# A transformer layer with mixture of experts: token rows scattered to a region per expert, routing in two rounds, expert weights split during attention

**Profiler page.** One profiled execution on the slowest core, in us unless ns is written; L12 is line 12 of the kernel. 1 busy time (PEld: TensorE's weight loads), 2 busy tenths in 40 slices (PEclk: granted clock), 3 DMA queues, 4 the chain that ended last, 5 costly groups with the idle time before them and its releaser, 6 DMA issues.

```text
span 1019.8 us, 25625 instructions
## 1 busy us (share of the span) xinstructions
PE 947.8 (93%) x10378; PEld 798.0 (78%) x10378; DVE 734.7 (72%) x1711; ACT 702.9 (69%) x848; POOL 766.7 (75%) x486
## 2 busy tenths in 40 slices
PE   7899999999999999999999999999999876388995
PEld 6568888888888888888888888888888754277884
DVE  4978796787868787978787787869782255856762
ACT  4048878887887878788878877887889854233440
POOL 1538878887887889788878887887889926667771
PEclk8769999999999999999999999999999978689997
DMA  3330304030312213030304031221300041011113
GB/s 101 83 73 13 84 1 93 3 84 4 89 29 58 60 34 85 1 93 1 84 3 92 12 74 29 65 57 29 69 17 24 24 129 44 1 39 49 44 36 128
DMA packets 32388, 51.95 MB, mean 51 GB/s; under 512 B 7280, under 2 KB 16756, under 8 KB 31248
## 3 DMA queue, kind: packets, MB, share of 16 engines
q1 hardware_dynamic: 29776, 46.11, 18.6%
q0 software_dynamic: 2496, 4.21, 1.4%
HBM read 12.86 MB, written 4.65 MB: 17 GB/s over the span
## 4 chain that ended last, share of the span: by engine, by line
PE 75%; POOL 8%; DVE 6%; issue 5%; DMA 3%; ACT 2%; SPq 0%; POOLq 0%; DVEq 0%
PE bg L1113 14%; PE st L1147 12%; PE st L1148 12%; PE pv L1172 6%; PE pv L1174 6%; PE pv L1176 6%; POOL p_lo L525 3%; PE bg L1052 3%; PE bg L1103 3%; PE bg L1053 2%; PE bg L1054 2%; PE st L1152 2%; POOL v_parts L568 2%; POOL y_dram L575 1%; DMA v_parts<-xn_dram,source 1%
## 5 line engine op out<-in xcount | busy, mean ns | idle before, releaser
L525 POOL TENSOR_TENSOR p_lo<-prob,p_hi 128x1024 f16<-128x1024 f32 x320 | 617.0, 1946 | 144.9 <-ACT p_hi L646 143.3
L645 ACT ACTIVATE prob<-st,p_bias 128x1024 f32<-128x1024 f32 x320 | 330.3, 1032 | 126.7 <-PE st L1148 100.6
L646 ACT ACTIVATE p_hi<-st,p_bias 128x1024 f16<-128x1024 f32 x320 | 328.3, 1026 | 0.0
L810 DVE TENSOR_REDUCE row_max<-bg 128x1 f32<-128x512 f32 x384 | 255.6, 686 | 16.0 <-PE bg L1113 11.0
L1147 PE MATMUL st<-big 128*128 128x512 f32 (+3 forms) x640 | 245.9, 384 | 2.1 <-ACT p_hi L646 1.2
L1113 PE MATMUL bg<-big 128*128 128x512 f32 (+3 forms) x640 | 240.9, 408 | 2.9 <-DVE v_parts L800 2.1
L1172 PEld LDWEIGHTS pv<-v_parts,p_hi 128*128 128x128 f16 x2176 | 197.4, 96 | 58.3 <-issue 39.5
L1172 PE MATMUL pv<-v_parts,p_hi 128*128 128x65 f16 x2176 | 236.0, 194 | 2.2 <-POOL p_lo L525 2.2
L1148 PE MATMUL st<-big 65*128 65x512 f32 (+3 forms) x640 | 235.7, 368 | 0.0
L1174 PE MATMUL pv<-v_parts,p_hi 128*128 128x64 f16 x2176 | 233.5, 195 | 0.0
L1176 PE MATMUL pv<-v_parts,p_lo 128*128 128x65 f16 x2176 | 231.7, 192 | 0.0
(11 more groups left out here) (218 smaller groups left out, 1275.1 us busy)
## 6 DMA issues: line engine op xcount, KB each, us to landing
big<-big SPq DMA_DIRECT2D x192, 128.0 KB, 2.3
big<-big SPq DMA_DIRECT2D x16, 512.0 KB, 4.3
big<-y_dram SPq DMA_DIRECT2D x4, 512.0 KB, 5.5
v_parts<-ffn_w SPq DMA_DIRECT2D x5, 352.0 KB, 3.2
w_raw<-qkv_w SPq DMA_DIRECT2D x8, 192.0 KB, 2.3
res<-x_t SPq DMA_DIRECT2D x4, 256.0 KB, 4.3
xn_dram<-attn SPq DMA_DIRECT2D x4, 256.0 KB, 2.3
out_t<-res SPq DMA_DIRECT2D x4, 256.0 KB, 2.3
```

The costliest lines, as they stand in the source:

```text
L525: nc.gpsimd.tensor_tensor(o, a, b, ALU.subtract).then_inc(p_lo_ready, 1)
L645: nc.scalar.activation(o32, src, ACT.Exp, bias=p_bias[:], scale=D ** -0.5)
L646: nc.scalar.activation(o16, src, ACT.Exp, bias=p_bias[:], scale=D ** -0.5).then_inc(exp_done, 1)
L810: nc.vector.tensor_reduce(row_max[:, t, c:c + 1], bank, AX_X, ALU.max).then_inc(bg_drained, 1)
```

**Timings so far.**

| | before |
|---|---|
| time, median of 3 (us) | 1023.76 (1021.32 to 1025.22) |
| profiled execution: its own time / span (us) | 1021.51 / 1019.8 |
| PE busy (TensorE) | 947.8 us, 93% |
| DVE busy (VectorE) | 734.7 us, 72% |
| ACT busy (ScalarE) | 702.9 us, 69% |
| POOL busy (GpSimd) | 766.7 us, 75% |
| mean granted TensorE clock | 0.951 |
| DMA | 51.95 MB in 32388 packets |

**Computes.**

```python
def attn(x):                                  # 1 x 2048 x 128
    qkv = einsum('bse,ehd->bshd', x, qkv_w) + qkv_b
    q, k, v = split(qkv, 3, axis=-1)
    logits = where(causal, einsum('bqhd,bkhd->bhqk', q, k) / sqrt(64), large_negative)
    return einsum('bqhd,hde->bqe', softmax(logits) @ v, out_w) + out_b

def ffn(x):
    shared = (silu(x @ shared_gate.T) * (x @ shared_up.T)) @ shared_down.T
    probs = softmax(x @ gate_w.T)             # 2048 x 8
    topw, topi = top_k(probs, 2);  topw /= topw.sum(-1)
    # an expert's output is added with its weight for the tokens that chose it
    return shared + sum(expert_e(x) * comb[:, e] for e in range(8))

x = x + attn(layernorm(x))
x = x + ffn(layernorm(x))
```

**Patch.** Tokens are routed in two rounds of 1024. The first round's routing runs during the last head and right behind it, the second within the shared expert's steps. Instead of building lists and gathering by index, GpSimd scatters each normalised row (130 words: the row, its result index and its weight) to a region of DRAM per expert, 32 scatters of 128 rows for each round, and SyncE loads whole tiles of 128 consecutive rows from an address that it reads into a register. The regions are filled beforehand with rows of zero, in eight transfers during attention. Nine tiles (EARLY) come from the first round alone. The experts' weights are split during attention, two pieces a head, stored to DRAM, and read back whole at the end. The low parts of the shared hidden values move from GpSimd to VectorE. A tile's result is multiplied by its weight as it leaves PSUM (ScalarE and VectorE), and the 64 matmuls of the output become VectorE additions in row layout.

```diff
-HRING, SRING = 4, 2
-FLAG = 3
+HRING, SRING = 2, 2
+FLAG = 2
 TILES = T * 2 // P + EXPERTS - 1
+EARLY = (T - EXPERTS * (P - 1) + P - 1) // P
 EW = 2 * 2 * F + 2 * FC * P
-XRING, YRING, AHEAD = 4, 4, 2
+XRING, YRING, AHEAD = 8, 12, 2
 SKIP = 8192
+ROW = P + 2
+DUMP = 32
+CAP_ROWS = EXPERTS * T + DUMP * P
+RSQRT_SEED = 0x5F376908
+RSQRT_STEPS = (1.5008789, 1.5000006)
+FILLS = 8
...
-TAIL = [("att_t", PAIRS - 1, 3), ("att_y", PAIRS - 1, 3)]
+TAIL = [("ranks", 0), ("att_t", PAIRS - 1, 3), ("att_y", PAIRS - 1, 3), ("turn", 2), ("turn", 3), ("rows_t", 2),
+        ("rows_t", 3), ("base", 0), ("logits", 1), ("base", 1), ("ranks", 1), ("base", 2), ("base", 3)]
+STAGED = [(e, j) for e in range(EXPERTS) for j in range(3)]
+STAGE_FROM = 1
...
+                if h >= STAGE_FROM + 1:
+                    staging(2 * (h - 1 - STAGE_FROM))
+                    staging(2 * (h - 1 - STAGE_FROM) + 1)
+                if 2 <= h < 2 + FILLS:
+                    k = h - 2
+                    n = CAP_ROWS // P // FILLS
+                    sp.wait_ge(fill_ready, 3)
+                    sp.dma_start(row_dram.rearrange("(f n p) c -> f p n c", f=FILLS, p=P)[k],
+                                 fill[:].rearrange("p (o c) -> p o c", o=1).broadcast_to([P, n, ROW])).then_inc(filled, 16)
...
+            def staging(k):
+
+                if k > len(STAGED):
+                    return
+                if k:
+                    e, j = STAGED[k - 1]
+                    w = stage_width(j)
+                    sp.wait_ge(stage_lo_ready, k)
+                    for low, source in enumerate((stage_hi, stage_lo)):
+                        sp.dma_start(part_place(e, j, low), part_shape(source[:, 0:w].bitcast(F32), j)
+                                     ).then_inc(stage_stored, 16)
+                if k < len(STAGED):
+                    e, j = STAGED[k]
+                    sp.dma_start(stage_raw[:, 0:stage_width(j)], ffn_w[e, :, j * FC * P:j * FC * P + stage_width(j)]
+                                 ).then_inc(stage_landed, 16)
...
+                sp.dma_start(experts[:, e, :].bitcast(F32), part_dram[e, :, :]).then_inc(e_landed[e], 16)
...
+            for i in range(TILES):
+                if i == 0:
+                    sp.wait_ge(table_ready, 1)
+                    sp.wait_ge(x_scattered[0], 16 * NT)
+                if i == EARLY:
+                    sp.wait_ge(table_ready, 2)
+                    sp.wait_ge(x_scattered[1], 16 * NT)
+                if i >= XRING:
+                    j = i - XRING
+                    sp.wait_ge(y_stored[j % YRING], 16 * (j // YRING + 1))
+                row = sp.value_load(tile_row[0:1, i:i + 1], min_val=0, max_val=CAP_ROWS - P)
+                sp.dma_start(gathered[i % XRING], row_dram[bass.ds(row, P), :]).then_inc(x_gathered[i % XRING], 16)
...
-            def hidden_lo(q):
-                pool.wait_ge(h_hi_ready, q + 1)
-                wait(pool, down_done, q - HRING + 1)
-                nc.gpsimd.tensor_tensor(h_lo[q % HRING], h32[q % HRING], h_hi[q % HRING], ALU.subtract
-                                        ).then_inc(h_lo_ready, 1)
...
-            def gather(i):
-                wait(pool, t_x_ready, i - XRING + 1)
-                nc.gpsimd.indirect_dma_start(
-                    out=gathered[i % XRING], out_offset=None, in_=xn_dram[:, :],
-                    in_offset=bass.IndirectOffsetOnAxis(ap=source[:, i:i + 1], axis=0),
-                    bounds_check=T - 1, oob_is_err=False).then_inc(x_gathered[i % XRING], 16)
+            def scatter_rows(g):
+                pool.wait_ge(places_ready, g + 1)
+                pool.wait_ge(rows_ready, 3 * 2 * (g + 1))
+                for t in range(8 * g, 8 * g + 8):
+                    for r in range(2):
+                        source = attn[:, t, :] if r == 0 else second[t // 4][:, t % 4, :]
+                        nc.gpsimd.indirect_dma_start(
+                            out=row_dram[:, :], out_offset=bass.IndirectOffsetOnAxis(ap=place_u[:, r, t:t + 1], axis=0),
+                            in_=source, in_offset=None, bounds_check=CAP_ROWS - 1, oob_is_err=False
+                            ).then_inc(x_scattered[g], 16)
+            def scatter_y(i):
                 pool.wait_ge(t_y_ready, i + 1)
                 nc.gpsimd.indirect_dma_start(
-                    out=y_dram[:, :], out_offset=bass.IndirectOffsetOnAxis(ap=target[:, i:i + 1], axis=0),
+                    out=y_dram[:, :],
+                    out_offset=bass.IndirectOffsetOnAxis(ap=gathered[i % XRING][:, P:P + 1].bitcast(U32), axis=0),
                     in_=t_y[i % YRING], in_offset=None,
                     bounds_check=2 * T - 1, oob_is_err=False).then_inc(y_stored[i % YRING], 16)
...
+            pool.wait_ge(filled, 16 * FILLS)
+            for g in range(2):
+                scatter_rows(g)
             for i in range(TILES):
-                if i + XRING + AHEAD < TILES:
...
+            def tile_y_low(i):
+                act.wait_ge(t_down_done, i + 1)
+                wait(act, t_y_ready, i - 1)
+                nc.scalar.activation(t_y_low[i % 2], t_y_bank[:, P:2 * P], ACT.Copy,
+                                     scale=gathered[i % XRING][:, P + 1:P + 2]).then_inc(t_y_low_ready, 1)
...
+                    if h == H - 1 and n == 17:
+                        router_exps(0)
+                    if n in STAGE_SLOTS and 0 <= 2 * (h - STAGE_FROM) < len(STAGED):
+                        stage_high(2 * (h - STAGE_FROM) + STAGE_SLOTS.index(n))
...
+            def places(g, bank):
+                t = tiles_of(g)
+                ranks = bank[:, 0:8 * EXPERTS].rearrange("p (t e) -> p t e", e=EXPERTS)
+                nc.vector.tensor_copy(count_now, bank[:, 8 * EXPERTS:9 * EXPERTS])
+                nc.vector.tensor_tensor(
+                    slot_at[:, t], ranks, region[:, 0:EXPERTS].rearrange("p (o e) -> p o e", o=1).broadcast_to(
+                        [P, 8, EXPERTS]), ALU.add).then_inc(bg_drained, 1)
+                dve.wait_ge(bg_drained, drained(("ranks", g)))
+                for r in range(2):
+                    own(nc.vector.tensor_tensor(hot_slot[:, r, t], hot[:, r, t], slot_at[:, t], ALU.mult))
+                own(nc.vector.tensor_reduce(place[:, :, t], hot_slot[:, :, t], AX_X, ALU.add))
+                nc.vector.tensor_copy(place_u[:, :, t], place[:, :, t]).then_inc(places_ready, 1)
...
+            def early_table():
+                tiles_counted(ALU.is_ge, 1)
+                running_ends()
+                own(nc.vector.tensor_scalar(gap[:, 0:EXPERTS], first_tile, -1.0, None, ALU.mult))
+                own(nc.vector.tensor_scalar(taken, first_tile, -1.0, float(EARLY), ALU.mult, ALU.add))
+                own(nc.vector.scalar_tensor_tensor(out=taken, in0=taken, scalar=0.0, in1=n_tiles, op0=ALU.max, op1=ALU.min))
+                table(0, EARLY)
+            def late_table():
+                dve.wait_ge(table_ready, 1)
+                tiles_counted(ALU.is_gt, 0)
+                own(nc.vector.tensor_tensor(n_tiles, n_tiles, taken, ALU.subtract))
+                running_ends()
+                own(nc.vector.tensor_tensor(gap[:, 0:EXPERTS], taken, first_tile, ALU.subtract))
+                table(EARLY, TILES - EARLY)
...
+            for q in range(STEPS):
+                hidden(q)
+                if q:
+                    hidden_lo(q - 1)
+                if q == 0:
+                    background_task(("att_t", PAIRS - 1, 3))
+                if q == 1:
+                    background_task(("att_y", PAIRS - 1, 3))
                 if q == 2:
-                    router_logits()
+                    background_task(("turn", 2))
+                    background_task(("turn", 3))
+                if q == 3:
+                    inverse_deviation(1)
+                    normal_rows(2)
+                    normal_rows(3)
                 if q == 4:
-                    router_top()
+                    background_task(("rows_t", 2))
                 if q == 5:
-                    router_at()
+                    background_task(("rows_t", 3))
+                    second_copy(2)
+                    second_copy(3)
                 if q == 6:
-                    router_weights()
-                    base(0)
+                    background_task(("base", 0))
+                    background_task(("logits", 1))
                 if q == 7:
-                    copy_counts()
+                    early_table()
+                if q == 8:
+                    background_task(("base", 1))
+                    router_top(1)
                 if q == 9:
-                    places()
-                    base(1)
-                if q == 10:
-                    dve.wait_ge(e_lo_ready, 12)
-                    tile_lists()
-            lane_lists()
-            expert_table()
-            base(2)
-            base(3)
-            copy_lists()
+                    router_weights(1)
+                    background_task(("ranks", 1))
```

(214 more changed lines are left out.)

520 lines of the change are left out of this document (216 added, 304 removed).

**Forecast.** Attention was taken as bound by TensorE, the tiles by GpSimd's indirect transfers. 17 us from the tiles, plus 3 from the output, minus 3 for attention and the longer last head, gave 17 us less: 1007 us, range 990 to 1030.

**Outcome.** Faster: a run takes 2.4% less time than it did.

| | before | after |
|---|---|---|
| time, median (us) | 1024.21 (1021.32 to 1025.22) | 999.67 (997.93 to 1005.68) |
| ratio, 95% interval | | 0.9764 (0.9738 to 0.979) |
| span of the profiled execution (us) | 1019.8 | 997.8 |
| PE / DVE / ACT / POOL busy (us) | 947.8 / 734.7 / 702.9 / 766.7 | 935.9 / 741.6 / 713.4 / 729.9 |
| DMA | 51.95 MB, 32388 packets | 82.03 MB, 70103 packets |

A forecast was written before the change was run, and what follows sets the result against it.

The forecast's parts named there:

- GpSimd no longer paces the tiles: Tile stage: GpSimd's two indirect transfers a tile, 2.6 us, set the pace; with gathers on SyncE about 2.15 us a tile.
- Attention is unchanged within some 3 us: Attention: bound by TensorE; splits and fills go to engines and queues with 17% or more to spare, so unchanged within 3 us.
- the strongest way to a slower kernel: Attention: eight fills delay the next head's one-row transfer by 5 us in each of eight heads, about 1047 us; slower 0.15.
- attention with its longer last head at 3 us more: Attention and last head: 3 us lost in the sum; the first round's places come at about 822 us.
- 64 row scatters, 84 us: Before the first result scatter: GpSimd issues 64 row scatters at 1.31 us, 84 us, ending near 864 and 907.
- idle 15 us of TensorE before the ninth tile: Tiles: after eight tiles TensorE idles some 15 us, as the ninth needs a buffer the first result scatter frees; starts near 913.
- The early tiles begin near 875: Start of the tiles: the first eight tiles begin near 875 us and have run by about 907.
- near 984 us: End of the tiles: after 31 tiles x 2.15 = 67 us the last result scatter leaves near 984 instead of 1001, 17 us earlier.
- The output gains four additions, less 3 us: Output stage of 19 us: loses matmuls of 8.8 us but gains four additions, 3 us less.

**Why the prediction was right, and where its steps were not.**

The time came out at 999.67 us against 1007 forecast in a range of 990 to 1030. The main cause was named, and two wrong steps cancelled.

**Main cause: GpSimd no longer paces the tiles.** Before, GpSimd issued one gather and one scatter a tile, 2.65 us for the two, while TensorE can do a tile in 2.1 us. The 39 tiles took 96.1 us from the first result scatter to the last, and 82.0 us after the change, 2.16 a tile (82.0 / 38), with TensorE busy 95% of the time and GpSimd 45%. With nothing but the gathers taken off GpSimd in the old kernel (plain loads from SyncE, still into four buffers) the stage took 80.0 us and the whole kernel 1007.1 instead of 1024.0 us, 17 us less, where the whole change gave 24. With three more buffers for the gathered rows instead, GpSimd kept its 2.66 us a tile, and the kernel took 1018.2 us: three more gathers, 4.0 us, were issued while GpSimd still waited for the first result. A shortage of buffers was not what paced the tiles. The Trainium skill ("DMA: Bandwidth & Descriptors", section "SWDGE vs HWDGE vs iDMA") says that for a transfer issued from GpSimd a core of that engine computes the descriptors, and that hardware does so for one issued from SyncE; the trace agrees as to GpSimd: each scatter holds it for 0.97 us, the next starts 1.28 us after it, and with the gathers issued from SyncE it was busy 37.2 of 80 us instead of 71.3 of 96.

**"Attention is unchanged within some 3 us": right up to the last head.** The splits, stores and fills run beside it (TensorE busy 669.6 of 670 us), and the last head's work is 0.3 us later at 779 us. The eight fills of 1.3 MB landed in 9.2 us each, and did not hold up the scores, which the prediction had named as the strongest way to a slower kernel.

**The last head was mis-sized.** The prediction put attention with its longer last head at 3 us more, with the first places at 822 us; attention ended 13.7 us later, and the first row scatter left at 832.3 us. TensorE, which works in order, stood 6.2 us before the turn of the normalised rows. VectorE's chain of normalisation was held up by GpSimd: two products of 8 values a row took 1.98 and 2.04 us, each until the end of a subtraction of GpSimd, and 0.17 us when one operand lay in PSUM. But that change alone gained nothing that could be measured (999.2 us), as the copy and the normalisations behind them waited in their place and TensorE still stood 5.7 us. Putting the turns later cost 9 us more (1009.0 us): GpSimd then had four subtractions in a row, TensorE stood 6.2 us all the same, and its clock stayed low for longer.

```profile
780.00:812.20 32.20, 29.57 (x455) 24.56 (x454) 7.43 (x13) 31.43 (x35) 32.15 (x18) 1.00 0.01 2
```

```profile
780.00:825.90 45.90, 36.29 (x491) 30.77 (x489) 30.20 (x93) 31.69 (x34) 32.77 (x17) 0.89 0.11 38
...
805.30:812.00 6.70, 6.68 (x52) 5.54 (x53) 3.97 (x12) 2.52 (x3) 0.35 (x1) 0.56 0.01 2
```

That is the busy time from 780 us to the end of attention (window, us, TensorE's matmuls, weight loads, VectorE, ScalarE, GpSimd, clock), first of the kernel before, then of the changed one. The 13.7 us come apart in two halves. TensorE is idle 9.6 us instead of 2.6 (45.90 - 36.29 against 32.20 - 29.57), 7.0 us more, of which 6.2 are the wait for the normalised rows. And it is busy 6.7 us more. Behind the wait its granted clock is 0.56, close to the lower of TensorE's two levels, 1.2 GHz; as an estimate, the 6.7 us of work in that stretch would have taken 6.7 x 0.56 = 3.8 us at full clock, so the clock is some 2.9 us of it and the first round's work, brought forward into the last head, the other 3.8.

**"64 row scatters, 84 us": wrong, the step that was miscounted.** The prediction had GpSimd issue that many ahead of the first result scatter. A round has 8 tiles of tokens and 2 choices, so there are 32 scatters, at 1.28 us each 41 us. From this followed the idle 15 us of TensorE before the ninth tile, which never came. The second 16 scatters ended at 899.6 us, while the early tiles ran.

**"The early tiles begin near 875": wrong by 17 us.** TensorE, which works in order, had its last task of the shared expert's steps at 887.8 us, turned the first tile's rows at 889.3 and went on with its products at 892; the second round's places came at 878, not 864. The prediction thus had the tiles start too early and then stand still; the two errors cancel, and its last result scatter, "near 984 us" (987 with the 3 us that its sum adds for attention), comes close to the measured 983.1 us by luck as much as by insight.

**What shortened the stage in front of the tiles.** From the end of attention to the first result scatter it fell from 92.8 to 75.2 us, or 17.6 us, 13.7 of which the longer last head took back. Holding the first tile until both rounds were scattered gave back 11.7 us of it (1010.3 us in all): the nine tiles from the first round hide the second round's routing and scatters. Leaving the splits of the experts' weights out of the old kernel took 4.5 us off the same stage. The remaining 1.4 us is hardly more than the stage differs between kernels that share it (92.8, 93.0 and 93.9 us); that the parts add up was not tried in one kernel.

**"The output gains four additions, less 3 us": right in kind, 4.0 us.** From the last result scatter to the end it took 14.7 us instead of 18.7. The old stage held 64 matmuls, 8.8 us in all, behind the load of the results; now VectorE adds as the blocks land.

```profile
983.11 2.13 DMA y_dram<-p_lo,v_parts
...
986.35 5.85 DMA big<-y_dram
992.22 0.70 DVE res L1143
992.95 0.69 DVE res L1145
993.64 0.70 DVE res L1143
994.37 0.69 DVE res L1145
```

That is the changed kernel's chain of work that ended last (start us, us, what): most of what is left there is the transfers, and of eight additions only four show.

**What to carry to other kernels.**

Where an engine issues indirect transfers, multiply its start-to-start time by their number per step and hold that against the busiest compute engine; if it is above, scatter once and load the rest with plain transfers from another engine. Count such transfers from the loop bounds, since a factor of two here moved every later point by tens of microseconds. Work moved beside a busy stage is only free if nothing in order waits for it: VectorE products of 0.17 us took 2 us beside GpSimd's subtractions, and TensorE and its clock paid for it.

**What the runs showed of the hardware that was not expected.**

VectorE instructions with 8 values a row, 0.17 us by themselves, ended with GpSimd's running subtraction of 2.1 us when both of their tensor operands lay in SBUF (1.98 to 2.06 us), and took 0.16 to 0.17 us under the same subtraction with one operand in PSUM. The Trainium skill ("SBUF — State Buffer", section "Who interferes with whom") says that a VectorE instruction with two SBUF inputs contends with a GpSimd one that reads SBUF, that copies and tensor-scalar operations in a two-port mode do as well, and that whichever comes second is blocked until the first ends. The trace agrees in both points: with the products freed, a copy of 8 values took 1.22 us and eight normalisations 4.01 instead of 2.14 us.
